# Windowed attention scores as 32-row products, two stages at a time on four PSUM banks

**Profile.** The page is one execution under the profiler, slowest core; times in us unless marked ns, Lnnn a source line. Parts: engine busy times, 40 slices in busy tenths (PEclk is TensorE's granted clock), DMA queues, the critical chain, the costliest instruction groups (busy, mean ns, idle before and its releaser), DMA issues.

```text
span 271.8 us, 6009 instructions
## 1 busy us (share of the span) xinstructions
PE 233.3 (86%) x2264; PEld 160.8 (59%) x2278; DVE 181.9 (67%) x478; ACT 133.7 (49%) x217; POOL 125.7 (46%) x141
## 2 busy tenths in 40 slices
PE   5789099599869999999799999997898779999980
PEld 2456088366547757555477666654675646788860
DVE  3689817879885756996986659978846473453323
ACT  2556415633881568419844594188511842242211
POOL 4334501101833495353364873443537534867522
PEclk9999759959997999999999999999999999999997
DMA  7986142113671322343358414432556004718201
GB/s 159 221 172 115 27 95 73 23 27 103 204 251 39 100 97 50 86 128 94 77 176 267 123 36 98 128 95 61 158 194 195 0 10 126 207 56 251 99 0 40
DMA packets 40127, 30.30 MB, mean 111 GB/s; under 512 B 17786, under 2 KB 31138, under 8 KB 40098
## 3 DMA queue, kind: packets, MB, share of 16 engines
q1 hardware_dynamic: 39522, 29.58, 40.3%
q0 software_dynamic: 144, 0.26, 0.6%
q10 hardware_dynamic: 432, 0.07, 0.2%
HBM read 22.98 MB, written 1.31 MB: 89 GB/s over the span
## 4 chain that ended last, share of the span: by engine, by line
PE 39%; DVE 20%; SPq 12%; ACT 12%; issue 8%; POOL 5%; DMA 2%; POOLq 0%; ACTq 0%; DVEq 0%
PE y_ps L1235 6%; SPq L323 5%; PE gate_ps L1193 3%; DVE pair_sb L908 3%; PE gate_ps L1195 3%; PE gate_ps L1194 3%; DVE row_max L824 3%; PE score_ps L1212 3%; ACT pair_sb L659 2%; ACT L659 2%; SPq L375 2%; PE y_ps L1212 2%; PE work_a L1149 2%; SPq L295 2%; ACT x L558 2%
## 5 line engine op out<-in xcount | busy, mean ns | idle before, releaser
L474 POOL TENSOR_TENSOR pair_sb<-pair_sb,route_wide 128x512 f32<-128x512 f32 x64 | 81.8, 1285 | 76.5 <-DMA route_wide<-route_dram 28.3
L659 ACT ACTIVATE pair_sb<-gate_ps 128x512 f32<-128x512 f32 x64 | 38.2, 597 | 73.8 <-PE gate_ps L1195 72.8
L1235 PE MATMUL y_ps<-pair_sb,down_t 128*128 128x512 f32 x96 | 50.7, 610 | 0.0
L1193 PE MATMUL gate_ps<-x_hi,gu_hi 128*128 128x512 f32 x64 | 41.6, 650 | 6.6 <-ACT pair_sb L659 6.6
L908 DVE TENSOR_TENSOR pair_sb<-pair_sb,up_even 128x512 f32<-128x512 f32 x32 | 21.9, 685 | 32.4 <-ACT pair_sb L659 24.3
L908 DVE TENSOR_TENSOR pair_sb<-pair_sb,up_odd 128x512 f32<-128x512 f32 x32 | 21.8, 681 | 17.6 <-PE up_odd L1195 8.2
L1195 PE MATMUL gate_ps<-x_lo,gu_hi 128*128 128x512 f32 x64 | 25.4, 397 | 0.0
L1194 PE MATMUL gate_ps<-x_hi,gu_lo 128*128 128x512 f32 x64 | 25.4, 397 | 0.0
L1193 PEld LDWEIGHTS gate_ps<-x_hi,gu_hi 128*128 128x128 f32 x64 | 12.3, 192 | 21.9 <-ACT pair_sb L659 11.8
L835 DVE STREAM_TRANSPOSE probs_t<-probs 128x1024 f32<-128x1024 f32 x16 | 19.1, 1226 | 0.4 <-ACT probs L625 0.4
L824 DVE TENSOR_REDUCE row_max<-score_ps 128x8 f32<-128x512 f32 x28 | 17.9, 680 | 0.7 <-PE score_ps L1092 0.7
(11 more groups left out here) (218 smaller groups left out, 464.7 us busy)
## 6 DMA issues: line engine op xcount, KB each, us to landing
route_wide<-route_dram SPq DMA_DIRECT2D x128, 128.0 KB, 3.1
qk_parts<-qk_split SPq DMA_DIRECT2D x36, 68.0 KB, 2.0
carry_kept<-carry_kept SPq DMA_DIRECT2D x4, 514.0 KB, 4.0
heads_out<-in_L_attn_x SPq DMA_DIRECT2D x5, 256.0 KB, 4.1
pair_sb<-in_L_ffn_gate_up_proj SPq DMA_DIRECT2D x4, 256.0 KB, 6.5
route_wide<-in_L_ffn_gate_up_proj SPq DMA_DIRECT2D x4, 256.0 KB, 4.8
v_own<-v_rows SPq DMA_DIRECT2D x48, 18.0 KB, 1.9
x_sb<-in_L_attn_x SPq DMA_DIRECT2D x3, 256.0 KB, 3.9
```

Of the source, the lines that this page charges most:

```text
L474: pool.tensor_tensor(hidden[:, p % HB, :], gated[:, n % GB, :], route_wide[:, n % RING, :], ALU.mult).then_inc(hidden_ready, 1)
L659: act.activation(silu_sb[:, p % 2, :], gate_ps[:], ACT.Silu).then_inc(silu_ready, 1)
L1193: pe.matmul(ps, w_hi, a_hi, start=start, stop=False)
L1235: pe.matmul(y_ps[:], down_t[:, p, :], hidden[:, p % HB, :], start=(p == 0), stop=(p == PAIRS - 1)).then_inc(down_done, 1)
```

**Starting point.**

| what | before |
| --- | --- |
| median of three runs | 274.04 us (273.82 to 275.4) |
| the profiled execution: its time, its span | 273.59 us, 271.8 us |
| busy: TensorE, VectorE, ScalarE, GpSimd | 86%, 67%, 49%, 46% |
| granted TensorE clock, mean; from 34 to 60 us | 0.957; 0.76 |
| values of sequence 0 in `v_rows` (ScalarE) | at 15.08 us |
| transposes of the routing weights start (one a sequence) | 60.18, 111.05, 166.18, 221.34 us |
| from 111.7 to 123 us: TensorE busy, VectorE busy | 11.09 us, 11.23 us of 11.30 |
| from 123 to 136 us: TensorE, VectorE, ScalarE busy | 10.70, 10.53, 11.73 us of 13.00 |

**Computes.**

```python
# x: (4, 512, 128), float32; 16 heads of 8; a window of +-16 keys
n = layernorm(x)
q, k, v = (heads(n @ W + b) for W, b in ((Wq, bq), (Wk, bk), (Wv, bv)))
scores = where(|query - key| <= 16, q @ k.T / sqrt(8), -inf)
x = x + layernorm(softmax(scores) @ v @ Wo + bo)
h = layernorm(x)                        # then 32 routed and 8 zero experts, 6 per token
w = top6(softmax(h @ cls.T) + bias) * 2.5
y = h * w[:, 32:].sum() + sum(w[:, e] * ((silu(h @ Wg[e].T) * (h @ Wu[e].T)) @ Wd[e].T) for e in range(32))
x = x + layernorm(y)
```

**Modification.** All sequences now use the 32-row products in place; `qk_parts` and its transfers are gone. Two stages (four lanes, on four row groups and four banks) are made at once, block by block. The mask is added with 32 rows. Values of sequences 2 and 3 are made in the work banks, which also hold two of the score banks. The query spreading, shifts, exponentials, transposes and value mixes move to other slots, the second mix into the same step. In the opening SyncE issues the second half of the expert weights after the value transfers, and further clock-keeping products stand between TensorE's pieces.

```diff
-    STAGES = [(hf, gp) for gp in range(HG // 2) for hf in range(2)]
+    STAGES = [(hf, gp) for hf in range(2) for gp in range(HG // 2)]
...
-        SP_AT = dict(x_again=-7, parts=-3, values=(0, 1, 2, 3), values_second=(-6, -5, -4, -3), x=4, keep=7, store=7)
-        PE_AT = dict(values_second=(-6, 2), mix_second=(-8, 2), ..., values=(-1, 0), turn_route=(-1, 2),
-                     scores=((1, 1), (2, 2), (3, 2), (4, 2)), turn_y=(6, 0), mix_first=(7, 1))
+        SP_AT = dict(x_again=-7, values=(-1, 0, 1, 2), values_second=(-6, -5, -4, -3), x=4, keep=7, store=7)
+        PE_AT = dict(values_second=(-6, 2), mix_second=(7, 2), ..., values=(-2, 0), turn_route=(-1, 2),
+                     scores=(((0, 2), (0, 1)), ((2, 2), (2, 3))),
+                     scores_second=(((-5, 2), (0,)), ((1, 1), (1,)), ((1, 2), (2,)), ((2, 2), (3,))),
+                     turn_y=(6, 0), mix_first=(5, 2))
-        ACT_AT: take_heads=(-7, 1), values=(-1, 0), exps=((3, 1), (4, 0), (6, 0), (6, 0))
+        ACT_AT: take_heads=(-7, 2), values=(-2, 2), exps=((2, 2), (2, 2), (4, 2), (4, 2))
-        DVE_AT: divide=(-8, 2), queries_01=(-1, 1), queries_23=(0, 1), shifts=((1, 1), (2, 2), (3, 2), (5, 0)),
-                queries_01_second=(-5, 2), queries_23_second=(-1, 1), probs=((5, 2), (6, 2), (6, 0), (7, 0))
+        DVE_AT: divide=(-8, 0), high_queries=(-3, 2), low_queries=(-2, 2),
+                shifts=((0, 2), (1, 2), (2, 2), (3, 2)), shifts_second=((-4, 0), (1, 2), (2, 2), (3, 2)),
+                high_queries_second=(-6, 2), low_queries_second=(-5, 2), probs=((4, 2), (4, 2), (5, 2), (5, 2))
...
+            inner, outer = (score_ps[:, 0], score_ps[:, 1]), ((up_odd[:], y_ps[:]) if s == 0 else (work_a[:], work_b[:]))
+            return inner if (STAGES[u][1] == 0) == (s == 0) else outer
...
             def opening():          # SyncE
                 load_x(0)
+                load_x(1)
                 sp.dma_start(table_sb[:], table).then_inc(table_in, 16)
...
-                load_x(1)
-
-                load_weights(sp, 0)
                 for dst, src in ((wo_sb, Wo), (bv_sb, ...), (cls_sb, cls_w), ...):
                     sp.dma_start(dst[:], src).then_inc(back_in, 16)
-                load_weights(sp, 1)
+
+                load_weights(sp, 0)
                 sp.wait_ge(dve_consts, DVE_SETS)
                 for c in range(4):
                     spread_values(0, c)
-                part_queries_keys(1)
+                load_weights(sp, 1)
...
+            def own_queries(a, low):        # VectorE
...
                 for h in range(HPG):
-                    dve.tensor_scalar(q_own[:, 2 * gp:2 * gp + 2, :, h, :],
-                                      qk_parts[:, 0, 2 * gp:2 * gp + 2, 0:S].rearrange("p g (b q) -> p g b q", q=QB),
-                                      own_head[0:PARTS * QB, h:h + 1], None, ALU.mult).then_inc(q_own_ready, 1)
+                    dve.tensor_scalar(q_own[:, low, :, h, :], (q_hi, q_lo)[low].rearrange("p (b q) -> p b q", q=QB),
+                                      own_head[:, h:h + 1], None, ALU.mult).then_inc(q_own_ready, 1)
...
+            def scores(a, us):              # TensorE
+                lanes = [(u, i) for u in us for i in range(2)]
...
+                    if not first(a) and u < 2:
+                        if STAGES[u][1] == 0:
+                            pe.wait_ge(v_rows_ready, 2 * (a + 1))
+                        else:
+                            pe.wait_ge(route_t_ready, a)
                     if u > 1:
+                        pe.wait_ge(shifted_ready, 2 * (a * NSTAGE + u - 2) + 2)
+                for u, i in lanes:
+                    hf = STAGES[u][0]
+                    pe.matmul(score_banks(a, u)[i], own_query[rows(u, i)], band_bf[rows(u, i), hf * 512:(hf + 1) * 512],
                               start=True, stop=False, skip_group_check=True)
...
+                for b in range(HALF):
+                    for u, i in lanes:
+                        product(u, i, b, 0, 0)
...
+                for b in range(HALF):
+                    for u, i in lanes:
+                        product(u, i, b, 0, 1)
+                    for u, i in lanes:
+                        last = product(u, i, b, 1, 0)
+                        if b == HALF - 1:
+                            last.then_inc(scores_done, 1)
...
             def opening():                  # TensorE
...
-                scores_in_place(0)
+                scores(0, (0, 1))
+                turn_xn(1)
+                queries_keys(1)
                 setup()
-                turn_xn(1)
-                scores_in_place(1)
-                queries_keys(1)
-                scores_in_place(2)
-                scores_in_place(3)
+                scores(0, (2, 3))
                 pe.wait_ge(setup_taken, 2)
                 turn_weights(0)
                 turn_weights(1)
                 mix_values(0, 0)
+                pe.wait_ge(shifted_ready, 2 * (NSTAGE - 1))
+                keep_clock(score_ps[:, 0], 8)
                 pe.wait_ge(shifted_ready, 2 * NSTAGE)
                 turn_weights(2)
                 turn_weights(3)
+                keep_clock(score_ps[:, 0], 4)
+                mix_values(0, 1)
```

More of the change, by code:

```diff
@@ L34, in shape_constants @@
     nb = S // QB
-    ident = np.eye(P, dtype=np.float32)
     p = np.arange(P)
+    own_query = (p[:, None] % QB == p % QB).astype(np.float32)
+    table = np.concatenate([np.eye(P, dtype=np.float32), own_query], axis=1)
     own_head = ((p[:, None] // HD) % HPG == np.arange(HPG)).astype(np.float32)
@@ L43, in shape_constants @@
         band[:, b] = np.where(seen, 0.0, NEG)
-    return ident, band.reshape(P, nb * KW), own_head
+    return table, band.reshape(P, nb * KW), own_head
 def build_block(nc, x, Wq, bq, Wk, bk, Wv, bv, Wo, bo, cls_w, cls_bias, w_gu, w_down, table, band, heads_table, out):
@@ L55, in build_block @@
     GW = HPG * HC
-    PARTS = 3
     HALF = NB // 2
@@ L59, in build_block @@
     LAST = NSEQ - 1
-    STAGES = [(hf, gp) for gp in range(HG // 2) for hf in range(2)]
+    STAGES = [(hf, gp) for hf in range(2) for gp in range(HG // 2)]
     NSTAGE = len(STAGES)
-    OPENING_STAGES = [(hf, gp) for hf in range(2) for gp in range(HG // 2)]
     GB, HB = 6, 4
@@ L72, in build_block @@
     POOL_SETS, DVE_SETS = 10, 3
-    CLOCK_SECOND_AT = {(-8, 2): 5, (-4, 2): 8, (-3, 2): 3}
+    CLOCK_SECOND_AT = {(-8, 2): 3, (-4, 2): 12}
     scale = 1.0 / float(np.sqrt(HD))
@@ L93, in build_block @@
         turn_ps = (gate_ps, up_even, up_odd, y_ps)
-        table_sb, own_head = sb("table_sb", [P, P]), sb("own_head", [P, HPG])
-        ident = table_sb[:]
-        ident_bf = sb("ident_bf", [P, P], BF16)
+        table_sb, own_head = sb("table_sb", [P, 2 * P]), sb("own_head", [P, HPG])
+        ident = table_sb[:, 0:P]
+        own_query = sb("own_query", [P, P], BF16)
         band_bf = sb("band_bf", [P, NB * KW], BF16)
@@ L137, in build_block @@
         q_lo, q_hi, k_hi, k_lo = (qk_split[:, i, 0:S] if i < 2 else qk_split[:, i, PAD:PAD + S] for i in range(4))
[L139 to L144, removed]
+        q_own = sb("q_own", [P, 2, NB, HPG, QB], F16)
         v_rows = sb("v_rows", [P, TILES + 1, HEADS, HC])
@@ L195, in build_block @@
             "q_hi_ready", "k_hi_ready", "q_lo_ready", "k_lo_ready", "q_own_ready"))
-        qk_parts_in = [sem(f"qk_parts_in_{gp}") for gp in range(2)]
         v_rows_ready, v_own_in, scores_done, shifted_ready, probs_ready = map(sem, (
@@ L247, in build_block @@
         TURNED_DVE = {(-8, 2): range(0, 4), (-5, 0): range(8, 12)}
-        SP_AT = dict(x_again=-7, parts=-3, values=(0, 1, 2, 3), values_second=(-6, -5, -4, -3), x=4, keep=7, store=7)
-        PE_AT = dict(values_second=(-6, 2), mix_second=(-8, 2), turn_heads=(-7, 2), project=(-6, 0), turn_xn=(-6, 2), queries_keys=(-5, 1),
-                     turn_x2=(-3, 0), logits=(-3, 1), values=(-1, 0), turn_route=(-1, 2),
-                     scores=((1, 1), (2, 2), (3, 2), (4, 2)), turn_y=(6, 0), mix_first=(7, 1))
@@ new lines, in build_block @@
+        PE_AT = dict(values_second=(-6, 2), mix_second=(7, 2), turn_heads=(-7, 2), project=(-6, 0), turn_xn=(-6, 2), queries_keys=(-5, 1),
+                     turn_x2=(-3, 0), logits=(-3, 1), values=(-2, 0), turn_route=(-1, 2),
+                     scores=(((0, 2), (0, 1)), ((2, 2), (2, 3))),
+                     scores_second=(((-5, 2), (0,)), ((1, 1), (1,)), ((1, 2), (2,)), ((2, 2), (3,))),
+                     turn_y=(6, 0), mix_first=(5, 2))
+        ACT_AT = dict(values_second=(-5, 0), take_heads=(-7, 2), first_norm=(-7, 2), take_xn=(-6, 2), queries=(-5, 2), second_norm=(-4, 0), keys=(-4, 1),
+                      take_x2=(-3, 0), route_exp=(-2, 0), values=(-2, 2), take_route=(-1, 2), take_y=(4, 0),
+                      exps=((2, 2), (2, 2), (4, 2), (4, 2)), tail_norm=(7, 2))
@@ L258, in build_block @@
+        DVE_AT = dict(divide=(-8, 0), first_statistics=(-8, 2), attention_statistics=(-6, 0), add_attention=(-5, 0),
```

(117 more changed lines are left out.)

**Predicted.** The prediction took value transfers, then VectorE's last transposes, to bound the opening's mixes, and a nearly always busy VectorE the later step: 274 - 4 - 4.5 = 265.5 us, given as 266 us, range 259 to 272.

**Effect.** Slower: a run takes 6.9% more time than it did.

The changed kernel takes 294.91 us (293.94 to 300.36) beside 274.72 us before in the same runs: 1.0695 times as long, 95% interval 1.0634 to 1.0755. The forecast was 266 us. The profiled execution took 293.94 us, with a span of 292.2 us.

What follows compares the result with a forecast made beforehand.

Steps and rivals of the forecast that it cites:

- I count 4 us gained: Opening: value transfers start some 3 us earlier, the first mix no longer bounds, VectorE's last transposes bound the second; 4 us gained.
- the larger table, the earlier load of sequence 1 and the joint first scores cost perhaps 1 us: Opening, at VectorE's last transposes and the second mix: these three together were to cost perhaps 1 us.
- 1.5 us gained per step from the query spreading: Later steps, VectorE: spreading of 4.39 us falls to an estimated 2.2 us; 1.5 us gained per step, 4.5 us for three.
- part of its own length: Later steps: the new spreading, two slots earlier on VectorE, delays the routing by part of its estimated 2.2 us.
- its strongest way to the slower side: Four lanes overlap no better than two, spreading holds up TensorE: some 3 us per step, about 279 us; chance of slower 0.09.
- TensorE's price "about even": Scores on TensorE: two stages cost 1.84 us before; 96 small products 2.5 us with two lanes, less if four overlap better.
- Nothing counted for TensorE's waits for a bank: Between score stages: waits shrink, but VectorE sees a pair of stages only when all four lanes are done; counted as nothing.

**Why the prediction was wrong.**

The main cause of the slowdown is the order of the work, together with twelve clock-keeping products, and not the 32-row products: three pieces were put ahead of work that others waited for, and the clock-keeping products at one place, raised from eight to twelve, came to stand where the work behind them was ready. With the three pieces put back behind that work, the twelve products taken out, and the 32-row products and joint stages kept, the kernel takes 1.0028 times the time before (0.997 to 1.0086) in place of 1.0695. By their own stretches:

| piece | ahead of what | cost |
| --- | --- | --- |
| the norm of the next sequence on ScalarE | the copy of the heads that the projection needs | 3.9 us in each of two steps |
| 256 KB of sequence 1 in SyncE's queue | the table that the first work needs | 4.5 us at the first pair of experts |
| the query spreading on VectorE | the routing weights | 1.4 and 2.7 us |
| twelve clock-keeping products on TensorE | the turn of x2, the experts' input | 5.1 us, 3.9 us net of the slower clock behind |

Changed one by one, in this order, they took the changed kernel's 294.06 us to 288.52, 289.74, 288.53 and 289.87 us. The entries must not be added up to the 20.35 us by which the last sequence starts later: the first pair came only 4.63 us late, because the opening also gained some 4 us, and 4.0 us lie in a stretch that none of the four explains (below). Their common size is shown by the run with all four changed. What eight products in place of twelve would cost there, no run shows.

- *"I count 4 us gained" in the opening*, by value transfers that start earlier: the mechanism was right, and so was its size, once one term is set right. With the load of the second sequence alone put back behind the table, the projection of the first sequence starts at 38.95 us, 3.9 us ahead of the kernel before (42.81 us). The step that failed is "the larger table, the earlier load of sequence 1 and the joint first scores cost perhaps 1 us": in the changed kernel that projection starts at 42.83 us, so the term took the whole gain. The load alone cost 3.9 us there, as all first work waits for the table, and TensorE, idle for 3.2 us, then worked at a lower clock (two products took 2.08 us, not 1.13). And the sum stopped there: the clock-keeping products further on, whose count stands in a table outside the lines of the diff shown, had no term, and the first pair came 4.63 us late. With all four places changed it starts at 53.25 us, 3.2 us ahead of the kernel before.
- *1.5 us gained per step from the query spreading*: the size was wrong, and the sign. Half the elements were taken for half the time, an estimated 2.2 us; it was 4.31 us, as before. A burst of four instructions takes 1.13 us where no large GpSimd instruction runs beside it; in the later steps both bursts had one beside them and took 2.15 and 2.16 us. And the forecast delay of the routing by "part of its own length" was too large to leave a gain: TensorE's wait for the weights grew to 2.69 us, and with the spreading behind the weights it was 0.30 us. The forecast named this hold-up as its strongest way to the slower side, at some 3 us per step; a forecast built on it would have been nearer.
- *The copy of the heads* for the projection was moved by one phase, behind a norm that waits for GpSimd, and the sum has no term for it. It is the largest single loss, 7.8 us in all.
- *TensorE's price "about even"*: too careful. Four lanes overlap well: two stages take 1.17 us, where the forecast bounded them by 2.5 us. This saving of 0.7 us per pair of stages is real, but it does not reach the end.
- *Nothing counted for TensorE's waits for a bank*: about right for two of three. The stretches from the first to the tenth pair of sequences 0 and 2, in which the scores are made, take as long as before (-0.9 and 0.1 us).

One part stays open: about 4 us of the changed kernel lie in the score stretch of sequence 1, where a stop of 2.17 us inside a mix (the products of weights and values) is followed by a lower clock (0.64 granted from 141 to 148 us). With all four places changed, the score stretches of sequences 1 and 2 still take 1.9 and 3.5 us more than in the kernel before, with stops of 2.67 and 2.08 us in them. No run was made to take the stops away, so a price of the new products on this way is not ruled out; the last section says what the traces show of them.

**What to carry to other kernels.**

When a change moves pieces between slots, list for each engine what each moved piece now stands in front of, and who waits for that: a move by one phase cost 7.8 us here, and the four places together the whole slowdown. A load put first in a queue, and products that only keep the clock, belong behind or beside what is waited for, not ahead of it. Price an instruction by the neighbours it will run beside: half the elements need not be half the time.

**What the runs showed of the hardware.**

In each of the two bursts of spreading at 112.89 and 117.71 us of the changed kernel one of the four instructions takes four times as long as its neighbours: the one beside which GpSimd works. By line, and in the timelines of VectorE and GpSimd:

```profile
L792 DVE TENSOR_SCALAR q_own<-qk_split,own_head x32: 340/348/1375, 16.4 to 184.9; 128x512 f16<-128x512 f16 x32
```

```profile
117.97 1.38 DVE L792 TENSOR_SCALAR q_own<-qk_split,own_head 128x512 f16<-128x512 f16 x1
...
117.92 1.27 POOL L459 TENSOR_TENSOR pair_sb<-pair_sb,route_wide 128x512 f32<-128x512 f32 x1 [3.29 <-DVE pair_sb L885]
```

The median is 348 ns, the longest 1,375 ns; the long one begins just after GpSimd's 1.27 us and ends 0.16 us behind its end, at 119.35 us. Two bursts with no such neighbour take 1.14 and 1.13 us, and the first of them has another GpSimd instruction beside it, on 4 elements a partition:

```profile
45.44 1.14 DVE L792 TENSOR_SCALAR q_own<-qk_split,own_head 128x512 f16<-128x512 f16 x4
...
45.61 1.05 POOL L427 TENSOR_TENSOR a_rstd<-a_var,minus_half 128x4 f32<-128x4 f32 x1 [11.77 <-DVE a_var L771]
...
51.72 1.13 DVE L792 TENSOR_SCALAR q_own<-qk_split,own_head 128x512 f16<-128x512 f16 x4
```

The Trainium skill, in "SBUF — State Buffer", section Terms, says that VectorE and GpSimd have a port pair in common, that one holds it for its whole instruction, and that the other is blocked meanwhile; the trace agrees for the 128x512 instruction, with 1.38 us in place of 0.35; by the profile's spans the small one of 1.05 us held up nothing.

The stops inside the mixes sit at a fixed count of TensorE's instructions. Timeline of TensorE, first the changed kernel, then the same without the twelve clock-keeping products, then with all four places changed:

```profile
145.11 0.34 PE L1120 MATMUL work_a<-v_own,probs_t 128*32 128x36 f32 x5 [2.17 <-issue]
...
154.60 0.42 PE L1120 MATMUL work_b<-v_own,probs_t 128*32 128x36 f32 x26 [0.86 <-issue]
```

```profile
148.13 0.33 PE L1120 MATMUL work_b<-v_own,probs_t 128*32 128x36 f32 x14 [2.02 <-issue]
```

```profile
138.87 0.33 PE L1120 MATMUL work_b<-v_own,probs_t 128*32 128x36 f32 x14 [2.67 <-issue]
```

With twelve products fewer ahead, the stop in the second mix moves from 26 to 14 products before the mix's end, whatever the time at which it comes: in the four kernels with the twelve every stop over 0.4 us leaves 26 products of a second mix or 5 of a first one, in the two without them 13 or 14 of a second. Its length goes from 0.44 us in the kernel before to 2.67 us with all four places changed.

What TensorE waits for there the timeline does not say, but the DMA records narrow it down. In the seven traces there are 17 such stops, and each ends 1.25 to 1.53 us behind the end of a 16 KB transfer on an instruction queue, q8 (137.49 and 138.87 us for the last one above). So the stops look like waits for TensorE's next instructions; no run was made that takes them away. The changed kernel has 2,667 matmul records, 2,264 before, and more of these transfers; from the two pages of the profile, the changed kernel first:

```profile
q8 instruction: 21, 0.34, 0.5%
```

```profile
q8 instruction: 18, 0.29, 0.5%
```
